# Scatters of the two choices counted on semaphores of their own, mean and variance joined earlier

### Which function is being tuned?

```python
x = L0_attn_h                                   # (4, 1024, 128)
x = x + L0_attn(layernorm(x))                   # causal, 16 heads of 8
x = x + L0_ffn(layernorm(x))                    # below
x = x + L1_attn(x)                              # RMS norm, 16 heads, 4 key heads
x = x + L1_ffn(x)                               # 128 -> 512 -> 128 with a sine term

def L0_ffn(x):
    probs = softmax(x @ router_w)               # 8 experts
    weights, idx = top_k(probs, 2)
    weights = weights / sum(weights)
    # each chosen expert: down(silu(gate(x)) * up(x)), added up with its weight
```

### What was edited?

Each row of `index` gets two semaphores, one per choice, in place of one. N1 waits for the first choice's four scatters of the block two earlier; the second choice's are waited for by GpSimd ahead of the copy and by VectorE ahead of W2. Whoever waited for all eight on one semaphore now waits for both. S1, S2 and AG move from units 12, 16 and 17 of a block to 11, 12 and 13.

```diff
@@ -182,7 +182,7 @@
     "vector": [steps({at(54, 2): [("TA", 0)], at(54, 6): [("TB", 0)], at(55, 1): [("TC", 0)], at(55, 5): [("TD", 0)],
                       at(55, 7): [("TE", 0)], at(56, 0): [("TF", 0)], at(56, 1): [("TG", 0)], at(56, 3): [("TH", 0)],
                       at(56, 4): [("TI", 0)], at(56, 5): [("TJ", 0)], at(57, 0): [("TK", 0)]},
-                     [("ADD", at(1, 2)), ("S1", at(1, 4)), ("S2", at(2, 0)), ("AG", at(2, 1)), ("N1", at(2, 5)), ("N2", at(2, 7)),
+                     [("ADD", at(1, 2)), ("S1", at(1, 3)), ("S2", at(1, 4)), ("AG", at(1, 5)), ("N1", at(2, 5)), ("N2", at(2, 7)),
                       ("SH", at(4, 2)), ("R1", at(4, 7)), ("R2", at(5, 0)), ("R3", at(5, 1)), ("R4", at(5, 3)), ("R5", at(5, 5)),
                       ("R6", at(5, 7)), ("R7", at(6, 2)), ("R8", at(6, 3)), ("R9", at(6, 4)), ("W1", at(6, 6)), ("W2", at(7, 0)),
                       ("IDX", at(7, 2)), ("I2", at(7, 3)), ("INT", at(7, 4))], EARLY_BLOCKS),
@@ -402,7 +402,7 @@
         pre = {n: sem("pre_" + n) for n in
                ("turned", "copied", "small", "small_read", "stats", "rstd", "normed", "exped", "picked", "indexed",
                 "tables")}
-        scattered = [sem(f"scattered{v}") for v in range(GU)]
+        scattered = [[sem(f"scattered{v}_{choice}") for choice in range(2)] for v in range(GU)]
         ex = {n: sem("ex_" + n) for n in
               ("turned", "h_ready", "gate", "up", "silu", "mul", "act_turned", "act_ready", "down", "y_ready", "target", "padded")}
         tile_in = [sem(f"tile_in{k}") for k in range(TS)]
@@ -438,6 +438,10 @@
             eng.nop(nofuse=True)
 
 
+        def rows_sent(eng, u, choice):
+
+            eng.wait_ge(scattered[u % GU][choice], 16 * GT * (u // GU + 1))
+
         @block.sync
         def _(sp):
             for b in range(B):
@@ -455,7 +459,8 @@
                     sp.wait_ge(pre["tables"], g + 1)
                     sp.wait_ge(s[0]["o_turned"], 2 * (NQ - 3) + AT_ONE)
                     for v in range(GU):
-                        sp.wait_ge(scattered[v], 16 * 2 * GT * (g + 1))
+                        for choice in range(2):
+                            sp.wait_ge(scattered[v][choice], 16 * GT * (g + 1))
                 if n >= TS:
                     sp.wait_ge(ex["turned"], n - TS + 1)
                     sp.wait_ge(ex["y_ready"], n - TS + 1)
@@ -589,7 +594,7 @@
                 apart(pool)
                 to = bass.IndirectOffsetOnAxis(ap=index[:, v, n // GT, n % GT:n % GT + 1], axis=0)
                 pool.indirect_dma_start(dispatch[u // GU][:, :], to, rows[:, u % 2, n // GT, n % GT, :], None)\
-                    .then_inc(scattered[v], 16)
+                    .then_inc(scattered[v][n // GT], 16)
 
             def inverse_rows(u):
                 inverse(pre["stats"], pre["rstd"], u, rtmp_r[:, u, :], mv_r[:, u, :, 1], rstd_r[:, u, :])
@@ -597,6 +602,8 @@
             def second_copy(u):
 
                 pool.wait_ge(pre["normed"], u + 1)
+                if u >= 2:
+                    rows_sent(pool, u - 2, 1)
                 apart(pool)
                 own.done(pool.tensor_scalar(rows[:, u % 2, 1, :, 0:D], rows[:, u % 2, 0, :, 0:D], 1.0, 0.0, ALU.mult, ALU.add))
                 for choice in range(2):
@@ -1568,7 +1575,7 @@
                 if half == 0:
                     dve.wait_ge(pre["rstd"], u + 1)
                     if u >= 2:
-                        dve.wait_ge(scattered[(u - 2) % GU], 16 * 2 * GT * ((u - 2) // GU + 1))
+                        rows_sent(dve, u - 2, 0)
                 for k in range(2 * half, 2 * half + 2):
                     last = dve.tensor_scalar(rows[:, u % 2, 0, k, 0:D], x[:, u * GT + k, :], mv_r[:, u, k, 0:1],
                                              rstd_r[:, u, k:k + 1], ALU.subtract, ALU.mult)
@@ -1625,6 +1632,8 @@
                     own.done(dve.tensor_tensor(r1[:, :], top[:, 0, :], top[:, 1, :], ALU.add))
                     own.done(dve.reciprocal(r2[:, :], r1[:, :]))
                 else:
+                    if u >= 2:
+                        rows_sent(dve, u - 2, 1)
                     own.done(dve.tensor_tensor(rows[:, u % 2, :, :, D + 1], top[:, :, :],
                                                r2[:, :].unsqueeze(1).broadcast_to([P, 2, GT]), ALU.mult))
 
@@ -1642,7 +1651,8 @@
             def index_rows(u):
                 v = u % GU
                 if u >= GU:
-                    dve.wait_ge(scattered[v], 16 * 2 * GT)
+                    for choice in range(2):
+                        rows_sent(dve, u - GU, choice)
                 own.done(dve.tensor_reduce(index_f[:, :, :], chosen[:, :, :, :], AX, ALU.add))
                 dve.tensor_copy(index[:, v, :, :], index_f[:, :, :]).then_inc(pre["indexed"], 1)
```

### What did one profiled run look like?

One profiled execution on the slowest core, in us unless ns is written; L12 is line 12 of the kernel. 1 busy time (PEld: TensorE's weight loads), 2 busy tenths in 40 slices (PEclk: granted clock), 3 DMA queues, 4 the chain that ended last, 5 costly groups with the idle time before them and its releaser, 6 DMA issues.

```text
span 1937.0 us, 30817 instructions
## 1 busy us (share of the span) xinstructions
PE 1737.0 (90%) x10574; PEld 716.4 (37%) x10574; DVE 1371.4 (71%) x2373; ACT 1133.1 (58%) x2396; POOL 307.7 (16%) x407
## 2 busy tenths in 40 slices
PE   4599999998888898899868999999999999999886
PEld 2234444443333345565421222222222222222365
DVE  6577777777666625446598888888888888884386
ACT  3246666665444554233341777777777777777776
POOL 4100000002222124536440000000000000000265
PEclk9679999999888999999865999999999999999998
DMA  7645454432220011222242011111111111000000
GB/s 213 154 89 122 113 145 115 73 38 40 40 40 13 17 30 41 55 63 68 69 113 25 12 19 18 19 19 18 17 18 17 17 18 17 1 2 1 1 20 25
DMA packets 97576, 93.73 MB, mean 48 GB/s; under 512 B 47214, under 2 KB 75507, under 8 KB 95376
## 3 DMA queue, kind: packets, MB, share of 16 engines
q1 hardware_dynamic: 79872, 48.01, 15.5%
q0 software_dynamic: 9920, 37.87, 5.5%
q10 hardware_dynamic: 7632, 5.88, 1.1%
HBM read 48.03 MB, written 40.86 MB: 46 GB/s over the span
## 4 chain that ended last, share of the span: by engine, by line
PE 70%; DVE 13%; ACT 5%; issue 4%; POOL 3%; DMA 2%; ACTq 1%; another core or an unknown queue 1%; POOLq 0%; DVEq 0%; SPq 0%
PE ps L848 20%; PE ps L832 17%; PE ps L799 16%; DVE rowmax L1481 7%; PE ps L1028 3%; PE ps L1008 2%; PE ps L1000 2%; ACT probs L1221 2%; PE ps L864 2%; DMA k_parts<-Q 2%; PE ps L1018 2%; ACTq L1138 1%; PE ps L802 1%; PE ps L835 1%; PE ps L985 1%
## 5 line engine op out<-in xcount | busy, mean ns | idle before, releaser
L1481 DVE TENSOR_REDUCE rowmax<-ps 128x1 f32<-128x1024 f32 (+7 forms) x1024 | 974.9, 987 | 252.0 <-PE ps L802 123.2
L1221 ACT ACTIVATE probs<-ps 128x512 f32<-128x512 f32 (+3 forms) x1792 | 860.3, 556 | 386.0 <-PE ps L832 221.0
L799 PE MATMUL ps<-K,Q 72*128 72x512 bf16 (+3 forms) x1792 | 541.0, 376 | 55.9 <-DVE rowmax L1481 48.3
L832 PE MATMUL ps<-Q,K 75*128 75x512 bf16 (+3 forms) x1792 | 535.6, 361 | 14.7 <-ACT probs L1221 10.6
L848 PE MATMUL ps<-probs,V 128*9 128x512 f32 (+3 forms) x3584 | 445.2, 558 | 0.0
L832 PEld LDWEIGHTS ps<-Q,K 75*128 75x128 bf16 x1792 | 165.4, 98 | 371.9 <-ACT probs L1221 266.4
L799 PEld LDWEIGHTS ps<-K,Q 72*128 72x128 bf16 x1792 | 151.0, 99 | 357.5 <-DVE rowmax L1481 189.6
L580 POOL TENSOR_SCALAR rtmp<-mv 128x4 f32<-128x4 f32 x8 | 1.9, 232 | 806.1 <-DVE mv L1400 806.1
L1726 DVE TENSOR_TENSOR Q<-ps,Q 128x352 f32<-128x352 f32 x78 | 40.9, 524 | 114.2 <-ACT Q L1268 82.7
L802 PE MATMUL ps<-causal,identb 128*128 128x128 bf16 x512 | 116.6, 230 | 0.0
L848 PEld LDWEIGHTS ps<-probs,V 128*9 128x9 f32 x3584 | 60.7, 89 | 144.8 <-ACT probs L1221 76.8
(11 more groups left out here) (227 smaller groups left out, 1423.1 us busy)
## 6 DMA issues: line engine op xcount, KB each, us to landing
dispatch<-wg POOLq DMA_DIRECT2D x16, 1170.0 KB, 9.3
Q<-q_parts SPq DMA_DIRECT2D x288, 64.0 KB
K<-k_parts SPq DMA_DIRECT2D x144, 64.0 KB
q_parts<-Q POOLq DMA_DIRECT2D x16, 384.0 KB, 3.7
Q<-dispatch SPq DMA_DIRECT2D x78, 65.0 KB
probs<-returned SPq DMA_DIRECT2D x8, 512.0 KB, 4.0
k_parts<-Q POOLq DMA_DIRECT2D x8, 384.0 KB, 7.1
V<-v SPq DMA_DIRECT2D x16, 144.0 KB
```

The source lines that it names most:

```text
L799: last = pe.matmul(buf[:, c:e], Q[0:CROSS, slot, j, i * P:(i + 1) * P], K[0:CROSS, slot, kj, c:e], start=True, stop=not diag)
L832: last = pe.matmul(ps[:, bank, c:HALF], K[0:KROWS, q, kj, t * P:(t + 1) * P], Q[0:KROWS, q, j, h * HALF + c:(h + 1) * HALF], start=True, s ...
L1221: act.activation(probs[:, (4 * m + j) % PR, c:HALF], ps[:, B_BANKS[(4 * m + j) % 3], c:HALF], ACT.Exp, scale=SCALE).then_inc(sl["exp_done" ...
L1481: dve.tensor_reduce(rowmax[:, par, 8 * j + i:8 * j + i + 1], score_a(i % 2)[:, 0:hd.keys(i)], AX, ALU.max).then_inc(sl["max_done"], 1)
```

### What were the times without the change?

| | before |
|---|---|
| median of three (us) | 1924.51 |
| the profiled execution: its own time / span (us) | 1938.88 / 1937.0 |
| mean granted TensorE clock | 0.943 |
| TensorE matmul busy | 1737.0 us, 90% |
| VectorE busy | 1371.4 us, 71% |
| ScalarE busy | 1133.1 us, 58% |
| GpSimd busy | 307.7 us, 16% |
| chain that ended last | PE 70%, DVE 13%, ACT 5%, issue 4%, POOL 3%, DMA 2% |

### What was predicted before the run?

TensorE and VectorE's row maxima bound the attention pass in turn. Three stretches give 19.3 us, the fourth wait about 6, together 25, less 2 to 3 for statistics: 1924.5 - 23, about 1902 us, range 1893 to 1914.

### Did it help?

Change in run time: -1.3%.

| | before | changed |
|---|---|---|
| median, us | 1923.21 (1921.65 to 1930.03, 4 runs) | 1900.41 (1892.87 to 1903.78, 4 runs) |
| ratio | | 0.9872, 95% interval 0.9838 to 0.9906 |
| span of the profiled execution, us | 1937.0 | 1901.6 |

The change takes 22.8 us off the median. The part behind the experts went the other way, 993.9 us before and 999.4 us changed, and took 993.5 to 999.4 us in all six profiles without an order that follows the edits. So stretches are compared here, not spans.

What follows compares the result with a forecast made beforehand.

Steps and rivals of the forecast that it cites:

- The mechanism: Rows of blocks 2 to 5: VectorE waits 16.9 us for eight scatters, TensorE stands, its clock falls; waiting for four ends this.
- The price of a wait: First layer's attention, second half: the three stretches with a wait give back 6.8, 5.9 and 6.7 us, 19.3 us together.
- The undisturbed stretch: The one block's stretch without the wait, 39.99 us at clock 1.00, against which the three long stretches were priced.
- The fourth wait: The remaining wait of normalised rows, of equal length to the others: about 6 us more, as an estimate.
- The deduction for the statistics: 2 to 3 us taken off the gain for a statistics pair that now sits closer to the row maxima.
- The second half of the change: GpSimd's queue: joining the four units sooner also frees the later four scatters, held behind the inverse deviation; no size given.
- The way to the other side: Earlier statistics delay a quad's first row maxima, GpSimd's inverse stays late, gap and low clock stay: about 1930 us; no separate chance.

### Why was the prediction right, and the terms that missed?

**The mechanism: right, and it is the main cause.** The prediction said that VectorE stood before the normalised rows of four blocks, 16.9 us in all, for the last scatter of the block two earlier; that TensorE, which needs the row maxima to free its score buffers, stood with it; that its clock fell afterwards; and that waiting for the first choice's four scatters takes all of this away. The changed kernel has no such wait, and the part from the residual add of block 2 to the first expert product, which holds all four places, went from 243.2 to 219.9 us, 23.3 us less, where the median moved by 22.8 us. With the two choices' scatters on semaphores of their own and the statistics left where they were, the kernel took 1897.03 us (kernel before on that chip: 1920.67). With the waits put back for two of the four blocks it took 1908.94 us. In the changed kernel with idle work of 5 us on VectorE in place of the waits it took 1930.25 us. What costs time is that VectorE is away from the row maxima, whatever keeps it away.

**The price of a wait: right in kind.** It was taken from whole stretches of the trace, with and without a wait, and not from the length of the wait. That was needed. Of the 23.3 us, 14.0 us are TensorE's idle time and 9.3 us are the same 1511 matmuls at a higher granted clock (0.98 in place of 0.92). The sum of the waits, 16.9 us, would have given 1924.5 - 16.9 = about 1908 us, within the range but 7 us off. The Trainium skill, TensorE: Matmul & The Clock Gate, "What's actually happening", says that the array's clock is set by how busy it has been recently and has a half-rate and a full level; the trace agrees on the levels, since the eight products that took 1.04 us ahead of the gap took 1.90 us behind it.

**The undisturbed stretch: too short.** A stretch is the time from one block's residual add to the next. The sum measured all three long stretches against one of 39.99 us at a clock of 1.00, and put 19.3 us on them. Without a wait they took 41.50, 40.30 and 41.50 us, two at 0.96, so they gave back 16.0 us (16.9 us with the statistics at their old units). The clock falls for a moment in some stretches even without the wait, and one clean stretch was no fair floor.

**The fourth wait: 1.4 us too small.** It was put at 6 us by analogy. The part that holds it went from 104.0 to 96.6 us, 7.4 us (7.7 us with the statistics at their old units).

**The deduction for the statistics: right in kind, about twice too large.** The prediction took off 2 to 3 us because the moved statistics sit closer to the row maxima, and no row stood behind the size. The traces show such a cost. With the statistics at their old units and the semaphores split, the part from block 2's add to the first expert product took 218.7 us; with both parts of the change it took 219.9 us, 1.2 us more, and TensorE waited 3.3 us and not 0.3 us for the division that the statistics now precede. The medians are too coarse for it: the ratio to before is 0.9871 (0.9829 to 0.9912) without the earlier statistics and 0.9872 (0.9838 to 0.9906) with them.

**The number: near by luck as well.** The forecast was 1902 us, the median 1900.4 us. Set against the kernel with the split alone, whose trace is free of the statistics' cost, the three stretches were put 2.4 us too high and the fourth wait 1.7 us too low, and the deduction was 0.8 to 1.8 us too large: errors that cancelled to about 1 us or less. The part behind the experts, which the forecast took as unchanged, varied by 6 us between single executions of these kernels.

**The second half of the change: not priced.** The prediction said that the earlier join frees the later scatters too, and left open what that is worth. It is a second way to the same wait, and a weaker one. Alone, it lets the last scatter start before the rows want their buffer, but not early enough for it to have landed: the four waits shrink from 4.2 us to 1.0 us each, and the kernel took 1911.57 us, ratio 0.9951 (0.9915 to 0.9987). On top of the split it gains nothing, as nobody waits for those scatters there any more, and it costs the 1.2 us above. The Trainium skill, DMA: Bandwidth & Descriptors, "Anatomy of one DMA — SWDGE (gpsimd) path", gives a DMA issued from GpSimd a fixed cost of about 2.0 us; the trace of the changed kernel agrees in size, with 2.3 us at the least and 2.4 us in the median from issue to landing (9.8 us at the most). A wait that comes within that time of its scatter is met late however promptly the scatter goes out.

**The way to the other side** (the inverse deviation late, the gap stays, 1930 us) did not come. Even with the statistics late, the inverse deviation ended 2.1 us before the rows started.

What the runs leave open: why, in single stretches without any wait, the clock falls for a moment (41.5 us at 0.96) and in others not (40.3 us at 1.00). The place is known: in the changed kernel it is behind the two small gaps on TensorE at the normalised rows. Of seven such stretches of blocks 2 to 4 without a wait, in three traces, four ran at 0.96 and three at 1.00; all eight with 4 to 5 us of VectorE's absence ran at 0.89 to 0.93. No run isolated what decides between the two.

### What carries over to other kernels?

Where one engine does side work between the steps of a loop that another engine depends on, a wait in that side work costs the loop more than its own length; price it from a whole stretch with it against several without it, clock included. Before moving work earlier to shorten a wait, look at what the waiter really needs: a buffer half of which is free may be written in that half, if each half has its own semaphore. And when a change has two halves that could each remove the same wait, time them apart: here one gave 23.6 us alone, the other 9.1 us, and both together no more than the first.

### What did the runs show of the hardware that was not expected?

- The granted clock fell behind gaps on TensorE far shorter than the 3.56 us of the kernel before: with gaps of 0.60, 1.18 and 1.15 us close together (the kernel with the earlier statistics alone), the eight products behind them took 1.90 us against 1.04 us ahead. In that kernel four waits of 1.0 us cost 8.9 us in the trace, unevenly: one stretch with such a wait kept its clock at 1.00 and took 41.2 us, another ran at 0.92 and took 44.2 us.
- The same two gaps, 0.52 and 1.14 to 1.15 us, came out both ways in one execution of the changed kernel: at blocks 2 and 4 the eight products behind them took 1.90 us, at block 3 they took 1.05 us, as ahead of them.
- One profiled execution in six had its experts 19 to 20 us longer than all others (235.4 against 215.6 to 216.5 us), with waits of up to 7.2 us that end in "remote" (another core or a queue that the profile could not name). Spans of two single profiles would have put the gain at 35.4 us; the medians say 22.8 us.
